# Second block's latent keys before the first fold, and undivided means, squares and keys in the first unit of an attention and feed-forward layer

### What does this kernel compute?

```python
def attn(x):                       # on _layernorm(x)
    q = (x @ Wq.T)                 # 8 heads of 256
    kv_latent = x @ Wkv_down.T     # 64 wide
    k, v = kv_latent @ Wk_up.T, kv_latent @ Wv_up.T
    attn = softmax(q k^T / 16)     # per head, full 2048 x 2048
    return (attn @ v) @ Wo.T
def ffn(x):                        # on _layernorm(x)
    return (silu(x @ wg.T) * (x @ wu.T)) @ wd.T   # hidden 3072, weights int / 127
x = x + attn(layernorm(x))
x = x + ffn(layernorm(x))
```

### What was edited?

On PE and DVE `kv(1)` and `kv_turn(1)` move ahead of `fold_q(0)`, and PE waits for the second block's statistics before the first queries and no longer at step 1. In the first unit each of `first_mean(2)`, `first_mean_sq(2)`, `kv(2)` and `first_mean_sq(3)` becomes one piece: behind step 3, behind step 5, ahead of step 8, behind step 9. `kv_turn(2)`, `first_mean(3)` and `kv_turn(3)` go from ahead of their step to behind it, `kv(3)` stays ahead of step 12, and `queries(1)` is cut into two halves behind steps 14 and 15. ACT's statistics calls move by up to one step.

```diff
@@ -498,44 +498,43 @@
             kv_turn(0)
             first_mean(1)
             first_mean_sq(1)
+            kv(1)
+            kv_turn(1)
             e.wait_ge(v_var, 1)
             e.wait_ge(a_msq, 1)
             e.wait_ge(v_mb, 1)
             fold_q(0)
-            kv(1)
+
+            e.wait_ge(v_var, 2)
+            e.wait_ge(v_mb, 2)
+            e.wait_ge(a_msq, 2)
             queries(0, PS[0][:, 0:512])
-            kv_turn(1)
 
 
             for h in range(NKC):
-                if h == 1:
-                    e.wait_ge(v_var, 2)
-                    e.wait_ge(v_mb, 2)
-                    e.wait_ge(a_msq, 2)
+                if h in (8, 12):
+                    kv(h // 4)
+                attend(0, h)
+                if h == 3:
+                    e.wait_ge(v_wat, 2)
+                    first_mean(2)
+                if h == 5:
+                    first_mean_sq(2)
                 if h == 8:
+                    kv_turn(2)
                     e.wait_ge(v_var, 3)
                     first_mean(3)
-                    kv_turn(2)
+                if h == 9:
+                    e.wait_ge(v_kvt, 3)
+                    first_mean_sq(3)
                 if h == 12:
-                    kv(3)
                     kv_turn(3)
-                attend(0, h)
-                if h in (1, 2):
-                    e.wait_ge(v_wat, 2)
-                    first_mean(2, 4 * h - 4, 4 * h)
-                if h in (3, 4):
-                    first_mean_sq(2, 4 * h - 12, 4 * h - 8)
-                if h in (6, 7):
-                    kv(2, 4 * h - 24, 4 * h - 20)
-                if h in (9, 10):
-                    e.wait_ge(v_kvt, 3)
-                    first_mean_sq(3, 4 * h - 36, 4 * h - 32)
                 if h == 13:
                     e.wait_ge(v_kvt, NTB)
                     e.wait_ge(v_var, NTB)
                     fold_q(1)
-                if h == 15:
-                    queries(1, M0)
+                if h in (14, 15):
+                    queries(1, M0, 4 * h - 56, 4 * h - 52)
 
 
             for u in range(1, NPAIR):
@@ -777,13 +776,12 @@
                 rstd(tb)
             for s in range(NKC):
                 expo(s)
-                if s == 3:
+                if s == 4:
                     square_mean(2)
-                if s == 6:
+                if s == 7:
                     rstd(2)
-                if s == 7:
                     square(3)
-                if s == 8:
+                if s == 9:
                     square_mean(3)
                 if s == 11:
                     rstd(3)
```

### What does the profiler show before the change?

The page is one execution under the profiler, slowest core; times in us unless marked ns, Lnnn a source line. Parts: engine busy times, 40 slices in busy tenths (PEclk is TensorE's granted clock), DMA queues, the critical chain, the costliest instruction groups (busy, mean ns, idle before and its releaser), DMA issues.

```text
span 827.2 us, 13930 instructions; the slowest of 8 cores (823.3 to 827.2 us)
## 1 busy us (share of the span) xinstructions
PE 801.8 (97%) x4656; PEld 370.3 (45%) x4656; DVE 340.2 (41%) x405; ACT 329.5 (40%) x389; POOL 152.6 (18%) x201
## 2 busy tenths in 40 slices
PE   7899999999999998999999999999999999999998
PEld 3333335545555543444444444444444444444444
DVE  2644555767786788641111122222222222222222
ACT  2467889999999993331111110000111111110000
POOL 8000001545545564112101010001210100000000
PEclk9999999999999999999999999999999999999999
DMA  8999931000000003096221311000923131001223
GB/s 132 164 206 185 257 99 62 2 2 2 2 1 2 2 2 51 5 149 102 28 48 29 50 28 24 1 0 6 160 41 50 26 52 25 1 1 67 100 102 139
DMA packets 18880, 49.78 MB, mean 60 GB/s; under 512 B 1792, under 2 KB 2432, under 8 KB 17792
## 3 DMA queue, kind: packets, MB, share of 16 engines
q0 software_dynamic: 13824, 32.12, 25.1%
q1 hardware_dynamic: 4992, 16.78, 5.6%
HBM read 72.61 MB, written 8.39 MB: 98 GB/s over the span
## 4 chain that ended last, share of the span: by engine, by line
PE 91%; DMA 4%; issue 2%; POOL 2%; ACT 1%; DVE 0%; ACTq 0%; POOLq 0%; DVEq 0%
PE pm L743 20%; PE pu L408 13%; PE ps L681 13%; PE ps L676 13%; PE ps L384 8%; PE pu L681 7%; PE pu L676 6%; PE pm L454 3%; DMA xr<-wq 3%; PE pm L443 2%; ACT att L772 1%; PE pm L332 1%; DMA wat<-wu 1%; PE pm L371 1%; PE pm L482 1%
## 5 line engine op out<-in xcount | busy, mean ns | idle before, releaser
L772 ACT ACTIVATE att<-ps 128x1024 bf16<-128x1024 f32 x256 | 244.7, 1028 | 30.9 <-PE ps L384 28.1
L743 PE MATMUL pm<-hid,att 128*128 128x512 bf16 x756 | 163.5, 379 | 0.0
L408 PE MATMUL pu<-att,kvt 64*128 64x512 bf16 x1024 | 152.6, 376 | 0.4
L802 ACT ACTIVATE kva<-ps 128x512 bf16<-128x512 f32 x64 | 38.1, 596 | 244.5 <-PE ps L676 244.4
L743 PEld LDWEIGHTS pm<-hid,att 128*128 128x128 bf16 x756 | 74.0, 98 | 89.2
L384 PE MATMUL ps<-att,kva 64*128 64x512 bf16 x512 | 104.1, 378 | 8.6 <-ACT att L772 2.7
L1025 DVE SCALAR_TENSOR_TENSOR hid<-ps,kva 128x512 bf16<-128x512 f32 x64 | 44.1, 690 | 159.1 <-PE ps L681 158.2
L1067 DVE TENSOR_TENSOR xr<-pm,xr 128x512 f32<-128x512 f32 x63 | 43.6, 692 | 119.6 <-PE pm L743 119.6
L408 PEld LDWEIGHTS pu<-att,kvt 64*128 64x128 bf16 x1024 | 57.5, 93 | 44.5 <-issue 29.7
L384 PEld LDWEIGHTS ps<-att,kva 64*128 64x128 bf16 x512 | 31.8, 93 | 68.3 <-issue 57.2
L681 PE MATMUL ps<-xh,wat 128*128 128x512 bf16 x256 | 60.5, 379 | 0.0
(11 more groups left out here) (129 smaller groups left out, 748.8 us busy)
## 6 DMA issues: line engine op xcount, KB each, us to landing
xr<-x SPq DMA_DIRECT2D x4, 2048.0 KB, 14.1
out<-xr SPq DMA_DIRECT2D x7, 1024.0 KB, 4.5
att<-wd POOLq DMA_DIRECT2D x24, 256.0 KB, 12.1
xh<-x POOLq DMA_DIRECT2D x4, 1024.0 KB, 21.7
xr<-wq POOLq DMA_DIRECT2D x8, 512.0 KB, 39.4
hid<-wo POOLq DMA_DIRECT2D x8, 512.0 KB, 67.4
wgu<-wg POOLq DMA_DIRECT2D x12, 256.0 KB, 5.1
wgu<-wu POOLq DMA_DIRECT2D x12, 256.0 KB, 5.9
```

The costliest lines, as they stand in the source:

```text
L408: m = e.matmul((UA, UB)[hd], kvt[ROWS[r], kc * 192 + hd * 64:kc * 192 + hd * 64 + 128], PT[s % NP][ROWS[r], hd * 512:(hd + 1) * 512], star ...
L743: m = e.matmul((M0, M1)[i % 2], WD[:, c * 1024 + o * 128:c * 1024 + (o + 1) * 128], hid_at(c, tb), start=(c == 0), stop=(c == NHALF - 1))
L772: e.activation(PT[s % NP], PS[s % 2], AF.Exp, scale=SC_ATTN).then_inc(a_exp, 1)
L802: e.activation(SILU[n % 4], GU[n % 3][0], AF.Silu, scale=INV127).then_inc(a_silu, 1)
```

### How fast was the old version?

| what | value |
|---|---|
| median of 3 runs | 829.34 us (829.16 to 830.44) |
| profiled execution, its own time | 828.79 us |
| its span (slowest core, core 2) | 827.2 us |
| spans of the eight cores | 826.3, 823.3, 827.2, 826.0, 824.7, 827.1, 826.4, 827.1 us |
| PE busy, share of the span | 801.8 us, 97% |
| ACT / DVE busy | 329.5 us, 40% / 340.2 us, 41% |
| one exponential, `att<-ps` 128x1024 (256 of them) | 1,028 ns |
| granted TensorE clock on core 2, 27 to 31 us | 0.57 |
| same on core 2, 20 to 24 us and 31 to 35 us | 1.00 |
| `fold_q` of the second pair, core 2 | 1.09 us |
| start of the second block's mean, core 2 | 20.61 us |

### Did it help?

The edit cost 0.68% of the run time.

The changed kernel takes 835.83 us (median of 4 runs, 834.95 to 836.51) against 829.89 us (the kernel before, now 4 runs, 829.16 to 830.95): a ratio of 1.0068, 95% interval 1.0052 to 1.0084, which is 5.6 us more. In some executions of any of these kernels the cores of a die run slower; times and ratios here leave those out. The profiled execution took 836.51 us, 7.7 more than that of the kernel before (828.79).

What follows compares the result with a forecast made beforehand. PE bounds the kernel through idle time up to the second unit on the slowest core. Between core 2 ending 0.8 us later and core 3 3.9 us later, 2.0 us more was taken: 831.3 us, range 829.6 to 832.9.

Steps and rivals of the forecast that it cites:

- the halves of the mean stood where scores 2 and 3 would wait; keys ahead of step 8 add a wait; 2.1 us lost: First unit: scores 2 and 3 each wait about 0.6 us, step 8 about 0.95 us; 2.1 us lost.
- core 2 gains 1.3 us ahead of its first scores, core 3 loses 1.8; I take 2.0 between the two: Before first scores: core 2 33.5 against 34.77, core 3 35.1 against 33.33; slowest core 2.0 us later.
- The other side that was named: Slowest cores lose the clock and the weights wait, exponential waits hide in slack: 828.4 us; no separate chance given.

Runs made afterwards that it cites:

- new front alone: Kernel before with the second block's keys and their turn moved ahead of the first fold, first unit and ACT as before: 832.55 us, ratio 1.0025.

### Why was the prediction wrong: waits found, clock and slowest core missed?

The forecast was 831.3 us, 2.0 more than before, likeliest slower; measured was a ratio of 1.0068, 5.6 us more. The direction and the kind of the waits were right. Two things failed: no term for the clock falling in the new order, and a slowest core taken midway between two cores, over a chain reckoned too short.

**The main cause.** Ahead of the first scores the change puts TensorE's work into a chain of round trips to VectorE and ScalarE that has no slack: this new front alone costs 0.25% (ratio 1.0025, interval 1.0014 to 1.0035). In the first unit the undivided pieces lay round trips open that the halves had covered: alone they cost 0.36% (1.0036, interval 1.0024 to 1.0047). With both, TensorE's clock falls to 1.2 GHz behind those waits on seven of eight cores, and this is about half of the whole: with only matmuls on zeros put into the gaps, every step coming when it did, the ratio fell from 1.0068 to 1.0035. Alone, the undivided pieces had the third block's mean at the lower clock on one core of eight, and the new front had nothing at it behind its chain on any, so the sum of the two, 0.61%, is near the whole without being an account of it.

**The step "the halves of the mean stood where scores 2 and 3 would wait; keys ahead of step 8 add a wait; 2.1 us lost"** was right in mechanism and near in size. The changed kernel shows 1.03 and 0.52 us of waiting for exponentials at steps 2 and 3, and 1.12 us at step 8; the 1.12 us at step 12 replaces 1.08 us of before. With the front changed as well and the old unit kept, the unit takes 28.35 us; with the new one, on the core whose clock stayed up, 30.97: 2.6 us. Half of it is made up to the end of the third block's keys, half from there to the second fold, where a wait of 0.58 us for VectorE's copy of the turned keys was not foreseen. Putting the third block's mean back in halves did not shorten the unit (31.1 us), so that piece alone is not to blame for it; which part of the rest is, was not tried.

**The clock was left out of the sum.** The forecast counted a lower clock only as something that the change takes away, in the hole of 2.70 us ahead of the first fold, where TensorE waited for the weights. That fall was real: in the kernel before, the second block's keys ran at the lower clock on four cores (2.6 to 3.5 us instead of 1.9), and the third block's mean on two others. But the changed kernel brings more falls of its own. It has no idle gap longer than 1.40 us between the second block's mean and the fourth scores, and yet on its slowest core the queries took 3.36 us and the third block's mean 3.02 us, where each takes 1.89 at 2.4 GHz; the granted clock was 0.57 over 33 to 37 us and again over 40 to 44 us. The queries were hit on three cores, the mean on seven. The Trainium skill, "TensorE: Matmul & The Clock Gate", section "A second HAM failure mode: psum-queue depth-cycling", tells of a kernel whose many short idles between groups of matmuls were enough to swing the clock between its two levels. The traces agree, though the idles here come from waits for other engines: gaps of 0.45 to 1.40 us, and 1.89 us again for both groups once the gaps were filled.

**The step "core 2 gains 1.3 us ahead of its first scores, core 3 loses 1.8; I take 2.0 between the two"** failed as a choice. The metric is the slowest core, so the late cores had to be taken, not a middle. The chain behind the second block's mean was said to be 12.9 us long and is 13.7, so core 2 gained 0.7 us and not 1.3. All of the missing 0.8 us lies ahead of the fold, which came 9.2 us behind that mean and not 8.4; 0.45 us of it is an idle gap just ahead of the fold. Behind the fold the forecast was right, 4.5 us to the first scores. The chain has no slack, so it hands on whatever makes that mean late. On four of the changed kernel's eight cores the first block's mean began about 1.1 us later than on the others (12.8 to 13.1 instead of 11.7 to 12.0 us), behind a wait of 2.5 to 2.9 us for the block, and then ran at the lower clock, 3.35 to 3.48 us instead of 1.89; their second block's mean began at 22.8 to 23.0 us instead of 20.0 to 20.4. The kernel before absorbs this, as its first fold waits for weights that come later on seven of its eight cores. With the new front alone, six more matmuls on zeros ahead of the first mean, which then took 1.89 us on every core, brought the ratio from 1.0025 to 0.9995; the same six on the kernel before left it at 1.0008 (0.9993 to 1.0024).

**The sum for the slowest core** closes for the two profiled executions, 834.9 against 827.2 us, which lie further apart than the medians. First scores at 38.18 instead of 34.77 us: 3.4 us, of which 1.5 are the queries at the lower clock and the rest the late second block on a longer chain. A first unit of 32.2 instead of 28.5 us: 3.8 us, of which 2.5 are waits and the rest is the mean at the lower clock. Behind the first unit 0.5 us remain.

That last stretch takes 761.9 to 765.9 us by core over all kernels of this study, the one before included, and most of the difference is made at one place: near 320 to 330 us TensorE waits 1.6 to 3.8 us for the feed-forward weights, and in 23 of 64 cases (eight profiled executions, eight cores each) the matmuls behind this wait run in part at the lower clock. Cores 0 and 7 of the changed kernel both start their second unit at 70.41 us and end 2.4 us apart (core 0 above, core 7 below):

```profile
329.45 2.74 PE L675 MATMUL pu<-xh,wat 128*128 128x512 bf16 x8 [3.11 <-DMA wat<-wg]
331.98 2.77 PE L680 MATMUL pu<-xh,wat 128*128 128x512 bf16 x8
...
328.13 1.89 PE L675 MATMUL pu<-xh,wat 128*128 128x512 bf16 x8 [1.93 <-DMA wat<-wg]
```

So which core is the slowest is settled in part here, far behind the change. That core 2 ended at 827.1 us, 0.1 earlier than before, comes from here too: its second unit started 1.8 us later, and its wait for these weights was 1.9 us shorter.

**The other side that was named**, a gain through the end of the weights' wait, came on some cores only: where the second block was early and the clock stayed up, the first scores started at 33.7 to 34.0 us, against 32.2 to 35.3 us over the eight cores before. The other cores, with first scores at 35.7 to 38.2 us, set the time. And the waits for exponentials did not hide in slack: the unit is 2.6 us longer where the clock stayed up.

### What carries over to other kernels?

Work that stands between two dependent steps is not only work: it hides a round trip to another engine, and taking the pieces together exposes it, here 2.6 us in one unit of sixteen steps. When a wait for a load is replaced by a chain of computation, ask what that chain now passes on that the load used to absorb, and forecast the slowest core, not a typical one. When a change adds several gaps of about a microsecond on TensorE close together, put a fall of its clock into the sum as a term of its own, and test it by filling the gaps with idle matmuls short enough to delay no step.

### What did the runs show of the hardware that was not expected?

The granted clock fell to 1.2 GHz although no gap in the stretch was longer than 1.40 us, and one such fall cost 1.1 to 1.7 us over eight matmuls of 1.89 us. It did not fall on every core with the same gaps: in the changed kernel the gaps ahead of the queries were the same within 0.2 us on all cores, and three of eight had them at the lower clock (3.36 to 3.55 us); with the new front alone, and the same gaps, no core had; with that front behind six more matmuls on zeros, three had again (3.19 to 3.38 us). Nor does the length of one wait decide alone: with the third block's mean back in halves, one core waited 3.18 us ahead of its first mean and then ran it in 1.89 us, while another waited 2.00 us and needed 2.36 us.
